# Routing tables of a mixture of experts: counts summed tile by tile, wide broadcast operations for narrow ones, expert numbers read at the top of a turn

**Trace summary.** How to read it: one execution, slowest core, us unless ns; L and a number is a source line. 1 busy time by engine, 2 the same in 40 slices (tenths; PEclk the granted TensorE clock), 3 DMA queues, 4 the chain that set the end, 5 groups by cost and what they waited for, 6 DMA issues and landing times.

```text
span 1053.5 us, 21245 instructions
## 1 busy us (share of the span) xinstructions
PE 902.6 (86%) x7910; PEld 584.0 (55%) x7911; DVE 763.8 (72%) x1135; ACT 267.1 (25%) x473; POOL 256.5 (24%) x363
## 2 busy tenths in 40 slices
PE   3799898989989898989888855899999479999997
PEld 1465565646555564655565544666666356555653
DVE  5768878887888788877887585555565467777773
ACT  1112112121211111121211102344443234434342
POOL 2000101010010001010100145556562234444431
PEclk8889989998999899999999886999999779999998
DMA  6101101110110010000000222544443222222210
GB/s 211 61 1 61 60 0 60 60 60 0 60 60 30 30 60 30 0 30 30 10 10 12 63 114 63 160 138 158 141 139 130 95 61 79 87 89 93 80 60 31
DMA packets 32296, 71.46 MB, mean 68 GB/s; under 512 B 6160, under 2 KB 6288, under 8 KB 32016
## 3 DMA queue, kind: packets, MB, share of 16 engines
q1 hardware_dynamic: 25568, 50.15, 13.5%
q0 software_dynamic: 6400, 20.98, 7.0%
q10 hardware_dynamic: 304, 0.01, 0.0%
HBM read 50.14 MB, written 20.97 MB: 67 GB/s over the span
## 4 chain that ended last, share of the span: by engine, by line
PE 40%; DVE 30%; issue 12%; POOL 11%; DMA 4%; DVEq 1%; POOLq 1%; ACT 1%; SPq 0%
PE ps L1098 38%; DVE w_exp L727 5%; DVE w_exp L757 4%; POOL rstd L399 3%; DVE stats L688 2%; DVE X L1012 2%; POOL veps L396 2%; DMA work<-x_rows,cols 2%; POOL w_exp L482 2%; DVE work L733 2%; PE ps L1102 2%; DVE work L747 2%; DVE xn L705 2%; DVE w_exp L1023 2%; POOL work L460 2%
## 5 line engine op out<-in xcount | busy, mean ns | idle before, releaser
L1098 PE MATMUL ps<-w_exp,work 128*32 128x256 f32 (+1 forms) x1504 | 205.8, 408 | 17.3 <-DVE w_exp L727 11.2
L757 DVE TENSOR_TENSOR w_exp<-ps,work 128x1024 f32<-128x1024 f32 x128 | 151.7, 1219 | 48.7 <-PE ps L1098 48.7
L1098 PEld LDWEIGHTS ps<-w_exp,work 128*32 128x32 f32 (+1 forms) x1504 | 114.1, 137 | 96.3 <-issue 44.5
L1098 PE MATMUL ps<-w_exp,w_att 64*64 64x256 f32 (+1 forms) x2080 | 150.5, 406 | 2.0 <-ACT w_exp L662 0.7
L727 DVE TENSOR_TENSOR w_exp<-work 128x1024 f32<-128x1024 f32 (+1 forms) x96 | 146.5, 1568 | 4.2 <-ACT work L536 4.2
L396 POOL TENSOR_SCALAR veps<-mv 128x1 f32<-128x1 f32 x64 | 26.2, 409 | 454.5 <-DVE mv L693 454.1
L1098 PE MATMUL ps<-work 32*128 32x256 f32 (+1 forms) x1156 | 100.0, 415 | 40.6 <-DVE w_exp L757 24.0
L1098 PE MATMUL ps<-work,w_shared 128*128 128x128 f32 x1024 | 130.1, 284 | 0.0
L1098 PEld LDWEIGHTS ps<-work,w_shared 128*128 128x128 f32 x1024 | 121.8, 197 | 12.5 <-issue 12.5
L1098 PE MATMUL ps<-w_exp 64*64 64x64 f32 (+1 forms) x1152 | 111.5, 272 | 3.9 <-DVE w_exp L1023 1.6
L1098 PEld LDWEIGHTS ps<-work 32*128 32x128 f32 (+1 forms) x1156 | 69.1, 202 | 82.4 <-issue 77.4
(11 more groups left out here) (145 smaller groups left out, 1050.2 us busy)
## 6 DMA issues: line engine op xcount, KB each, us to landing
y_slots<-work SPq DMA_DIRECT2D x48, 256.0 KB, 2.8
ctx_t<-in_ctx SPq DMA_DIRECT2D x32, 256.0 KB, 2.8
w_exp<-in_w_gu SPq DMA_DIRECT2D x16, 512.0 KB, 3.8
X<-in_x SPq DMA_DIRECT2D x16, 256.0 KB, 4.0
w_exp<-in_w_dn SPq DMA_DIRECT2D x16, 256.0 KB, 4.4
x_rows<-work SPq DMA_DIRECT2D x16, 256.0 KB, 2.0
out<-w_exp SPq DMA_DIRECT2D x16, 256.0 KB, 2.0
w_shared<-in_w_sgu SPq DMA_DIRECT2D x1, 2048.0 KB, 8.4
```

The lines of the kernel that those rows point to most:

```text
L757: dve.tensor_tensor(half_slot(n).rearrange("p (w c t) -> p c w t", w=GW, c=4), ps[:, bank:bank + 2, :].rearrange("p b (h w t) -> p (b h) w ...
L1098: return pe.matmul(out, lhsT, rhs, start=start, stop=stop, **kw)
```

**Starting point.**

- median of 3 runs: 1056.01 us (1054.27 to 1060.39)
- the profiled execution: its own time, its span: 1055.28 us, 1053.5 us
- TensorE matmuls (PE): 902.6 us busy, 86% of the span
- VectorE (DVE): 763.8 us, 72%
- ScalarE (ACT), GpSimd (POOL): 267.1 us, 25%; 256.5 us, 24%
- granted clock, mean over the run: 0.945 of full speed
- chain that ended last, by engine: PE 40%, DVE 30%, issue 12%, POOL 11%, DMA 4%
- indirect gathers of rows (L460): 48, 68.4 us busy on POOL, 1424 ns each

**Task.**

```
def reference(x, ctx, gates, weights...):
    x = x + tanh(g_xattn[0]) * L0_xattn(layernorm(x), ctx)      # 8 heads, a window of 16 positions
    x = x + tanh(g_ffn[0])   * L0_ffn(layernorm(x))             # 16 experts, below
    x = x + tanh(g_xattn[1]) * L1_xattn(layernorm(x), ctx, ctx) # 8 heads over channels
    x = x + tanh(g_ffn[1])   * L1_ffn(layernorm(x))             # weights of 4 bits by a table, and a bias
    return x

def L0_ffn(x):                                # x: (32, 64, 512) -> 2048 tokens of 512
    x2 = x.reshape(-1, 512)
    g_s, u_s = split(x2 @ shared_w_gate_up.T)
    shared = (silu(g_s) * u_s) @ shared_w_down.T
    probs = softmax(x2 @ gate_w.T)            # 16 experts
    vals, idx = top_k(probs, 2)
    vals = vals / sum(vals)
    combine = sum(one_hot(idx, 16) * vals[..., None], axis=1)
    g, u = split(einsum('th,eih->eti', x2, w_gate_up))
    out_e = einsum('eti,ehi->eth', silu(g) * u, w_down)
    return einsum('eth,te->th', out_e, combine) + shared
```

**Patch.** It does four things. (1) During layer 0 GpSimd adds each tile's marks into running counts, `counts`; the sum over the tiles in front is then part of the accumulating matmuls, so VectorE's prefix scan over tiles goes, and the matmuls for tiles 0 to 14 are issued ahead of the last tile's. (2) The first slot tile of each expert is added to the rank, so one product and one reduction give both row and slot tile. (3) The 32 comparisons for `to_row` and 32 for `to_tile` become four broadcast operations of 1024 elements and two of 768 on VectorE, and two multiplications by the token's number, one on VectorE and one on GpSimd; steps of the last tile's shared part, the numbers of the experts and the unpacking of layer 1's table come after, and the buffers move. (4) TensorE reads the expert numbers of a turn, and again those of the turn before it, at the turn's top instead of in front of each use.

The diff without the moves of buffers inside `work` and the list of semaphore names:

```diff
...
@@ -93,6 +92,7 @@
         ctx_t = sb("ctx_t", [P, T])
         xn = sb("xn", [P, T])
         xo = sb("xo", [P, T])
+        counts = xo[:, 0:(TILES + 1) * EXPERTS].rearrange("p (i e) -> p i e", e=EXPERTS)
         onehot = sb("onehot", [P, TILES, 2, EXPERTS])
         margin = sb("margin", [P, TILES])
         comb = sb("comb", [P, 2, TILES])
@@ -191,7 +187,7 @@
         w2s = lambda n: carve(w_shared, "2s", n)
         code = w2s(4 * T).rearrange("p (o i) -> p o i", o=4)
         picked = w2s(4 * T).rearrange("p (o i) -> p o i", o=4)
-        to_tile = w2s(TILES * SLOT_TILES).bitcast(F16).rearrange("p (c s) -> p c s", s=SLOT_TILES)
+        to_tile = [t[:, 0:TILES * SLOT_TILES // 2].bitcast(F16).rearrange("p (c s) -> p c s", s=SLOT_TILES) for t in (xn, ctx_t)]
         bits = picked.rearrange("p o i -> p (o i)").bitcast(I32).rearrange("p (b m n) -> p b m n", b=4, n=8)
 
         w3 = lambda n: carve(w_exp.rearrange("p e n -> p (e n)"), 3, n)
@@ -264,6 +260,10 @@
 
             slot, h = AV_SLOTS[n]
             return zr[slot][:, h * (SLOT // 2):(h + 1) * (SLOT // 2)]
+
+        def token_of(h):
+
+            return token[:, h * 8:(h + 1) * 8].unsqueeze(2).unsqueeze(3).broadcast_to([P, TILES // 2, 2, SLOT_TILES])
 
         N_FIRST = 2 + 2 + 1
         N_LAYER1 = 2
@@ -324,13 +324,13 @@
             turn(TILES - 2, expert=False)
             turn(last, expert=False)
             store_x2(last)
-            sp.wait_ge(s.v_projected, TILES)
-            sp.dma_start(ctx_t[:, :], c_rows[0:P, :]).then_inc(s.ctx_loaded, 16)
             sp.wait_ge(s.w_done, STEPS * TILES)
             load(lut, a["lut4"], s.tables_loaded)
             load(words, a["words"], s.tables_loaded)
             for e in range(EXPERTS - LATE_EXPERTS, EXPERTS):
                 load_expert(e, s.late_loaded)
+            sp.wait_ge(s.ids_ready, 1)
+            sp.dma_start(ctx_t[:, :], c_rows[0:P, :]).then_inc(s.ctx_loaded, 16)
 
             with sp.Fori(0, TURNS) as it:
                 for u in range(UNROLL):
@@ -377,6 +377,7 @@
             pool.wait_ge(s.ident_done, 1)
             pool.affine_select(out=ident[:, :], in_=ident[:, :], compare_op=ALU.not_equal, fill=1.0, base=0,
                                pattern=[[-1, P]], channel_multiplier=1).then_inc(s.ident_done, 1)
+            pool.memset(counts[:, 0, :], 0.0).then_inc(s.counted, 1)
             pool.memset(heads, 0.0).then_inc(s.heads_done, 1)
             pool.wait_ge(s.heads_done, 1)
             for f in range(2):
@@ -403,6 +404,17 @@
                 pool.tensor_tensor(X[:, bass.ds(i, 1), :], X[:, bass.ds(i, 1), :], xffn.unsqueeze(1),
                                    ALU.add).then_inc(s.ffn_added, 1)
 
+            def count(i):
+
+                pool.wait_ge(s.routed, i + 1)
+                pool.wait_ge(s.counted, 2 * i + 1)
+                pool.tensor_tensor(counts[:, bass.ds(i + 1, 1), :], counts[:, bass.ds(i, 1), :],
+                                   onehot[:, bass.ds(i, 1), 0, :], ALU.add).then_inc(s.counted, 1)
+                pool.wait_ge(s.r_link, R_LINKS * (i + 1))
+                pool.wait_ge(s.counted, 2 * i + 2)
+                pool.tensor_tensor(counts[:, bass.ds(i + 1, 1), :], counts[:, bass.ds(i + 1, 1), :],
+                                   onehot[:, bass.ds(i, 1), 1, :], ALU.add).then_inc(s.counted, 1)
+
             def turn(i, before2=True, before=True, after=True):
                 if before:
                     root()
@@ -411,6 +423,8 @@
                 if before2:
                     pool.wait_ge(s.bc_done, ROUNDS * i + 1)
                     add_ffn(i - 2)
+                if before:
+                    count(i - 1)
 
             root()
             turn(0, before2=False, before=False)
@@ -436,18 +450,16 @@
 
             pool.affine_select(out=tri, in_=tri, compare_op=ALU.is_ge, fill=0.0, base=-1,
                                pattern=[[1, P]], channel_multiplier=-1).then_inc(s.tri_ready, 1)
+            pool.memset(wl, 0.0).then_inc(s.added, 1)
             root()
             add_ffn(TILES - 2)
 
-            pool.wait_ge(s.slots_ready, 1)
-            add_ffn(TILES - 1)
-            pool.wait_ge(s.ffn_added, TILES)
+            pool.wait_ge(s.p_to_tile_ready, 1)
+            pool.tensor_tensor(to_tile[1].rearrange("p (i k) s -> p i k s", k=2), to_tile[1].rearrange("p (i k) s -> p i k s", k=2),
+                               token_of(1), ALU.mult).then_inc(s.p_to_tile_ready, 1)
+            pool.wait_ge(s.ids_ready, 1)
             pool.wait_ge(s.x2_stored, 16 * TILES)
-            for c in POOL_CHOICES:
-                pool.tensor_scalar(to_tile[:, c, :], slot_no, base[:, c:c + 1], token[:, c // 2:c // 2 + 1],
-                                   ALU.is_equal, ALU.mult).then_inc(s.p_to_tile_ready, 1)
-            pool.memset(wl, 0.0).then_inc(s.added, 1)
-            pool.wait_ge(s.ids_ready, 1)
+            pool.wait_ge(s.u_done, TILES)
 
             def gather_slots(it):
                 for u in range(UNROLL):
@@ -462,6 +474,7 @@
                                             ).then_inc(S_(f"gathered{u}"), 16)
 
             gather_slots(0)
+            add_ffn(TILES - 1)
             with pool.Fori(1, TURNS) as it:
                 gather_slots(it)
 
@@ -889,27 +902,16 @@
 
             dve.wait_ge(s.r_link, R_LINKS * TILES)
             dve.wait_ge(s.routed, TILES)
+            dve.wait_ge(s.counted, 2 * TILES - 1)
+            last = TILES - 1
+            link(dve.tensor_tensor(counts[:, TILES, :], counts[:, last, :], onehot[:, last, 0, :], ALU.add))
+            link(dve.tensor_tensor(counts[:, TILES, :], counts[:, TILES, :], onehot[:, last, 1, :], ALU.add))
             dve.wait_ge(s.tri_ready, 8)
-            dve.tensor_copy(row_no16, row_no).then_inc(s.numbers_ready, 1)
-            dve.tensor_copy(slot_no16, slot_no).then_inc(s.numbers_ready, 1)
-            link(dve.tensor_tensor(chosen, onehot[:, :, 0, :], onehot[:, :, 1, :], ALU.add))
             dve.wait_ge(s.ranked, 1)
 
 
             n_rank = TILES * EXPERTS
-            dve.memset(scan[0][:, 0:EXPERTS], 0.0)
-            link(dve.tensor_copy(scan[0][:, EXPERTS:], ps[:, 5, 0:n_rank]))
-            src = scan[0]
-            for n, d in enumerate((1, 2, 4, 8)):
-                dst = scan[(n + 1) % 2]
-                w = d * EXPERTS
-                dve.tensor_copy(dst[:, 0:w], src[:, 0:w])
-                link(dve.tensor_tensor(dst[:, w:], src[:, w:], src[:, 0:n_rank + EXPERTS - w], ALU.add))
-                src = dst
-            link(dve.tensor_tensor(src[:, 0:n_rank], src[:, 0:n_rank], ps[:, 4, 0:n_rank], ALU.add))
-            rank = src.rearrange("p (i e) -> p i e", e=EXPERTS)
-
-            link(dve.tensor_scalar(cnt, rank[:, TILES, :], float(P - 1), None, ALU.add))
+            link(dve.tensor_scalar(cnt, ps[:, 4, n_rank:n_rank + EXPERTS], float(P - 1), None, ALU.add))
             link(dve.tensor_copy(cnti, cnt))
             link(dve.tensor_scalar(cnti, cnti, 7, None, ALU.logical_shift_right))
             link(dve.tensor_copy(ntile, cnti))
@@ -921,25 +923,41 @@
                 link(dve.tensor_tensor(dst[:, d:], src[:, d:], src[:, 0:EXPERTS - d], ALU.add))
                 src = dst
             link(dve.tensor_tensor(first, src, ntile, ALU.subtract))
-            gate_in(TILES - 1)
-            up_in(TILES - 1)
-
+
+
+            link(dve.scalar_tensor_tensor(rank, first.unsqueeze(1).broadcast_to([P, TILES, EXPERTS]), float(P),
+                                          ps[:, 4, 0:n_rank].rearrange("p (i e) -> p i e", e=EXPERTS), ALU.mult, ALU.add))
             link(dve.tensor_tensor(prod, onehot[:, :, :, :],
-                                   rank[:, 0:TILES, :].unsqueeze(2).broadcast_to([P, TILES, 2, EXPERTS]), ALU.mult))
+                                   rank.unsqueeze(2).broadcast_to([P, TILES, 2, EXPERTS]), ALU.mult))
             link(dve.tensor_reduce(pos, prod, AX.X, ALU.add))
-            link(dve.tensor_tensor(prod, onehot[:, :, :, :].rearrange("p i k e -> p (i k) e"),
-                                   first.unsqueeze(1).broadcast_to([P, 2 * TILES, EXPERTS]), ALU.mult))
-            link(dve.tensor_reduce(base, prod, AX.X, ALU.add))
             link(dve.tensor_copy(posi, pos))
             dve.tensor_scalar(rowi, posi, P - 1, None, ALU.bitwise_and)
             link(dve.tensor_scalar(tili, posi, 7, None, ALU.logical_shift_right))
             dve.tensor_copy(rowf, rowi)
-            link(dve.tensor_copy(tilf, tili))
-            link(dve.tensor_tensor(base, base, tilf, ALU.add))
+            link(dve.tensor_copy(base, tili))
             dve.scalar_tensor_tensor(slot_of[:, :, :].rearrange("p i k -> p (i k)"), rowf, float(SLOT_TILES), base,
                                      ALU.mult, ALU.add).then_inc(s.slots_ready, 1)
 
-            am = at_most[:, 0:SLOT_TILES // 2 * EXPERTS].rearrange("p (s e) -> p s e", e=EXPERTS)
+            def rows_of(g):
+                c = slice(8 * g, 8 * (g + 1))
```

(107 more changed lines are left out.)

**Forecast.** One chain, TensorE's routing then VectorE's tables, bounds the way to the expert turns, which TensorE bounds at 10.8 us each. Savings of 3.2, 3.1, 2.6 and 4.6, about 13 us, with reads at zero, gave 1043 us, range 1033 to 1053.

**Outcome.** Run time stayed within half a per cent, up by 0.34%.

The changed kernel took 1059.78 us (median), the kernel before 1054.9 us, each over 20 runs: a ratio of 1.0034 over all runs, with a 95% interval of 1.0022 to 1.0046 (the medians alone lie 4.9 us, or 0.46%, apart). It is slower by a third to half of a per cent; 1043 us was forecast. The profiled execution took 1060.34 us, its span is 1058.6 us.

What follows compares the result with a forecast made beforehand.

Steps and rivals of the forecast that it cites:

- The tables: Chain from layer 0's last tile to the first expert turn: shortened in four places, about 13 us, all on the path.
- rank sums in front of half the gate products: TensorE before the tables: rank sums go ahead of 8 of the 16 gate products, 3.2 us less.
- no scan and fewer steps up to the slots: VectorE up to the slots: prefix scan gone, 3.1 us; then 7.6 us falls to about 5.0, 2.6 us less.
- broadcast comparisons up to the ids: Slots to ids' copy, 13.8 us: seven wide operations about 7.7 us, last products some 1.5; 4.6 us less.
- the way from the ids on stays the same: After the ids' copy: the gathers that start the expert turns wait for it, and their own length doesn't change.
- The reads: Top of each expert turn: about 1.0 us shows, gaps around down products give back about that; zero, ±8 us over the stage.
- The read: TensorE's expert number read: 0.30 us, some 0.45 with register work; six in a row about 2.7 us.
- The head start: TensorE in an expert turn: the read at 704.6 stands 1.7 us ahead of its product.
- What is given back: Gaps around each turn's down products: about 1.0 us returned; a read there leaves a gap of 0.38 us.
- The rival in the prediction: Expert turns: six reads hide behind nothing, cost 2.7 us, return 0.9; sixteen turns add 29, about 1072 us; slower 0.07.

**Why the forecast of a gain was wrong.**

**The main cause.** Reading six expert numbers at the top of an expert turn made TensorE stand still there for 1.4 to 1.7 us in thirteen of the sixteen turns and 1.0 us in one more, and gave back less than half of it. With the reads put back in front of their uses and all else changed, the kernel took 1043.12 us, a ratio of 0.9866 to the kernel before; with only the early reads in the kernel before it took 1068.71 us, a ratio of 1.0124. The whole change, at 1.0034, is the two together: a gain of 1.3% with the reads left alone, and a loss of 1.2% from the reads by themselves, or 1.7% as 1.0034 less 0.9866, two ratios from different sets of runs. In the profiled executions layer 0 became 4.1 us longer, the tables 13.1 shorter, the expert turns 11.2 longer and the way to layer 1 2.8 longer; the rest hardly changed, and the span grew by 5.1.

**The tables: right in size, in part by luck.** The prediction took 13 us off the path between layer 0 and the expert turns. From the last tile's normalisation to the first transpose of act2 (the activated gate products of an expert turn) the traces show 55.9 us before and 42.8 after: 13.1. Term by term, forecast and measured: rank sums in front of half the gate products, 3.2 and 3.3 (but with the reads put back the same matmuls took 6.76 us instead of 5.55, which leaves 2.1); no scan and fewer steps up to the slots, 3.1 and 2.6, together 5.7, and about 5.5 (609.38 to 619.94 before, 610.31 to 615.36 after); broadcast comparisons up to the ids, 4.6 and 4.2.

The last term came out for other reasons than the forecast's. Three of the four 1024-element operations took 1.21 us, close to the 1.23 of another line that the forecast borrowed; one took 2.49, beside GpSimd's multiplication. The narrow comparisons before had a longer stop of this kind, beside GpSimd's clearing of a buffer, which the change also moved out of the way. Before (a narrow comparison has a median of 0.24 us), then after:

```profile
630.53 2.07 DVE L956 TENSOR_SCALAR work<-work 128x128 f16<-128x128 f16 x2
630.66 1.80 POOL L449 MEMSET work<- 128x2048 f32 x1
```

```profile
618.31 2.12 POOL L458 TENSOR_TENSOR ctx_t<-ctx_t,work 128x768 f16<-128x768 f16 x1 [15.36 <-DVE ctx_t L948]
L943 DVE TENSOR_TENSOR work<-work x3: 1210/1210/2487, 619.0 to 622.6; 128x1024 f16<-128x1024 f32 x3
```

All narrow comparisons took 10.2 us (622.78 to 632.96), all wide operations 8.4 (615.36 to 623.78). So the wide form itself gave 1.8 of the 4.2 us, stops included; the rest is steps put behind the ids. That the stops come from GpSimd's work is read from the times, not tested.

**That the way from the ids on stays the same: a wrong reason, a small error.** From the ids' copy to the first expert product it was 12.8 us before and 11.9 after, but another chain sets it. The last shared down product, which the change issues behind the products of the ids, took 6.18 us instead of 3.70; then follow 3.02 us of ScalarE's copy and three reads. The granted clock tells why the product was slow. Over 620 to 630 us after, and over 616 to 620 us before (columns: stretch, its length, then busy us and instructions of PE, PEld, DVE, ACT and POOL, the granted clock, DMA share, GB/s):

```profile
620.00:630.00 10.00, 6.35 (x30) 3.29 (x31) 7.44 (x11) 0.00 (x0) 3.33 (x6) 0.50 0.18 52
```

```profile
616.00:620.00 4.00, 3.66 (x8) 1.40 (x8) 3.73 (x12) 0.30 (x1) 0.00 (x0) 1.00 0.00 0
```

After, it ran at 0.50 (1.2 GHz of 2.4), behind the short products of the ids, between which TensorE waited about 2 us for comparisons (2.15 us up to 619.25, 1.96 up to 621.56); before, it ran at 1.00, ahead of them.

**The reads: the term that was mis-sized.** The prediction put a read at 0.45 us, six at 2.7 us, of which 1.0 would show at the top of a turn, and set that equal to the gaps that vanish around the down products: zero, give or take 8 us. This zero is the step that failed; it measured 11.2 us over the turns and 2.8 behind them. Three numbers were in it.

The read: a load took 0.30 us as forecast, but successive reads start about 0.76 us apart (699.6, 700.4, 701.2, 701.9, 702.7 in one turn). The load, two register operations and the check make 0.52; the rest are four pauses of about 0.06 between them. The first load of this lump took 0.77, so six reads lasted 5.0 us.

The head start: the first read of a lump began 3.5 us before the last queued product ended, where the prediction had read a distance of 1.7. The sequencer (the part of the engine that issues its instructions) issued the block of down and gate products from 705.4 to 710.0 us, and TensorE worked on it from 705.52 to 713.54; with no read among the gate products it gets that far ahead. What shows at the top is the difference, 1.5 us. The one lump that was shorter than its head start, 4.0 us (639.6 to 643.6) in the second turn, left no gap; with only three reads at the top the lump ended about 1 us before the queued products did, and the kernel took 1045.15 us, a ratio of 0.9879.

What is given back: 0.38 from the shorter block and about 0.25 from the gap in front of it. Over all turns it is 174.8 us for 163.6, 11.2 more; with the early reads alone in the kernel before 174.0, 10.4 more. Another 1.3 us shows before the last down products, where nothing is queued: 1.82 us of "issue" after, 0.54 before. Behind this longer stand the last down products took 4.33 us at a granted clock of 0.66 (821 to 826 us), where they had taken 2.92 at 1.00 (818 to 821.2 us).

The Trainium skill bears on the head start (Perfetto Trace Analysis, Sequencer Loop): a sequencer pushes engine instructions into a queue and carries out control instructions itself. The traces agree, with the reads as such instructions: the reads of the next turn start 3.5 us before the last product of this one ends, and a lump that is longer than this is seen as a gap.

**The rival in the prediction** (six reads that hide behind nothing, 29 us more, 1072 us) named the right place and the right sign. Its premise was wrong: 3.5 of the 5.0 us do hide. It was held to be unlikely because the zero was taken as the middle of a range of ±8 us. But this zero was the difference of two uncertain terms, and an error in it counts in every turn, while the tables' 13 us come once.

**The counts in layer 0: little or nothing lost.** In the middle of layer 0 the reciprocal of each tile comes 35.4, 35.4 and 38.4 us after the one before it, in turn, before and after; only which tiles have the long step differs. Layer 0 ends 4.1 us later in the profiled execution. The kernel with the reads put back has the same layer 0 and ends it at 598.7 us, 0.8 later than before. The other 3.3 us go with the granted clock: the execution after has one more long step near the end of layer 0 (540.7 to 579.0 us), and over 545 to 552 us its clock is 0.52, where the other two show 1.00:

```profile
545.00:552.00 7.00, 6.72 (x60) 4.08 (x64) 4.14 (x7) 0.00 (x0) 0.79 (x3) 0.52 0.00 0
```

```profile
545.00:552.00 7.00, 5.80 (x96) 3.75 (x96) 6.58 (x9) 0.00 (x0) 1.71 (x3) 1.00 0.00 0
```

(The first is after, the second the kernel with the reads put back.) What decides where such a stretch falls stays open. The granted clock is seen in the times too: of the 20 runs of the changed kernel the five with a mean granted clock of 0.947 took 1057.65 to 1058.45 us, the six with 0.942 took 1059.77 to 1062.59. Open too is what fills the pauses within a read, and why the first load of a lump is longer than the others.

**What to carry to other kernels.**

In this kernel a register read in TensorE's instruction stream cost nothing as long as the queued products in front of it lasted longer than the reads with their register operations: three reads in a row were hidden behind the gate products, and six were not. The advice drawn from it: spread such reads, each behind a long group of queued products, rather than gather them at one place; measure the distance from the start of one read to the start of the next in the trace, not the length of the load. When a change has a part that happens once and one that happens in every turn of a loop, size the second first, and test the parts apart: here a gain of 1.3% and a loss of about the same size hid each other.

**What the runs showed that was not expected.**

Successive register reads on TensorE's queue stand 0.76 us apart, though each load takes 0.30. TensorE's sequencer ran 3.5 us ahead of the running products when these were long gate products with no read between them. One and the same layer 0 ended 3.3 us apart in two executions (598.7 and 602.0 us), with a stretch of half clock as the difference that the profile shows. VectorE's operations that ran beside a long one of GpSimd stretched in the tables of both kernels: 2.49 us for 1.21 after, 2.35 for 0.24 before.
